# Light and routing stage: a combined transposing sum, another round pattern, an earlier row lookup

## The chip, the cores and the metric

One core of a Trainium2 chip runs the whole program. The metric is the device time of one execution in microseconds (us). Its engines are named PE (TensorE: matrix products), DVE (VectorE), ACT (ScalarE), POOL (GpSimd) and SP (SyncE, which issues most DMAs). Each runs its own instructions in program order and waits for the others on semaphores.

## The reference, cut to what matters

Two transformer layers work on 4 x 2048 tokens of 512 features. The last step of the second layer is a feed-forward stage with routing. All tokens go through a light network; for each of the four sequences 512 tokens are chosen, and only they go through a heavy network as well:

```python
light_out = feed_forward(x, light_gamma, light_w1, light_b1, light_w2, light_b2)     # 512 -> 256 -> 512, gelu
s = jnp.einsum('bnd,d->bn', x, routing_token)
effective_k = min(NUM_HEAVY * FETCH_K_RATIO, n)                                      # 576
scores = coor_descent(s, effective_k, N_ITERS, EPS)                                  # 50 iterations
sel_scores, sel_idx = jax.lax.top_k(scores, NUM_HEAVY)                               # 512 of 2048
...
return light_out + heavy_out

def coor_descent(s, k, n_iters, eps):
    logk = jnp.log(jnp.asarray(k, dtype=s.dtype))
    def step(ab, _):
        a, b = ab
        sb = (s + b) / eps
        a = eps * (logk - jax.scipy.special.logsumexp(sb, axis=-1, keepdims=True))
        b = -jax.nn.relu(s + a)
        return ((a, b), None)
```

One iteration of the descent is, in exponentials, a sum over all tokens of a sequence of min(ex, cap), divided by 576, which is the next cap.

## The kernel before

The program runs stage after stage: attention and experts of the first layer, attention of the second, then the merged light and routing stage (`mixed_phase`), then the heavy stage (`heavy_phase`). Between two stages stands a barrier of all engines.

In `mixed_phase` the light network runs over NG = 16 groups (g0 to g15) of 512 tokens. For a group n, PE computes inner(n,0) and inner(n,1) (24 products of 512 columns), transposes the next group's tokens in four z_turn(n+1,k) blocks, and computes four output blocks in halves: outer(n,0,0), outer(n,1,0), z_turn(n+1,3), outer(n,0,1), outer(n,1,1), then outer(n,2,0), outer(n,3,0) and their second halves. Each product is three matrix instructions, in lines 80 to 82, because every operand is split into a high and a low part. ACT applies gelu (line 2134) and makes the high parts (lines 2114, 2137). DVE makes the low parts, z_low(n+1,k) in line 2050 and split_h(n,f) in line 2055, and adds the output block to the residual in result(n,t), line 2061, into l_xs or c_wide_rows by turns. Two output banks are used by turns, so outer(n,2,0) waits for result(n,0). POOL adds the output bias to the residual rows (line 1826) once SP has loaded them; SP loads group n's rows into the buffer of group n-2 after storing that group's results (lines 1775 and 1777). PE's clock follows its activity and is shown as PEclk.

Beside that, DVE works through the routing: a generator `routing()` whose steps are drawn off by `advance(count)` between DVE's light steps. The list that says how many is `paces(n)`: ten counts for a group, ahead of split_h(n,0), z_low(n+1,0), split_h(n,1), z_low(n+1,1), z_low(n+1,2), result(n,0), result(n,1), z_low(n+1,3), result(n,2), result(n,3). The scores lie 64 in each of 128 partitions, 32 partitions for a sequence. The routing is:

- the descent: 49 iterations in nine rounds (SIZES), one round in each of g0 to g8. An iteration is a step kept (line 1899: min(ex, cap) with an accumulated sum for each partition), and `over_rows`, the sum over the 32 partitions of a sequence. It is three steps: the partial sums are widened to 32 equal columns (line 1856, or 1854 for seven columns), transposed in blocks of 32 x 32 (line 1860) and reduced (line 1864 or 1866). Between two rounds ACT takes a logarithm and two exponentials.
- the threshold: 11 steps over seven candidates each (lower, count, over_rows of seven columns, kind, edge, cand; lines 1916 to 1933), two and three quarters in a group from g9 on.
- ranks and one-hot rows: short steps, then two `spread` and eight `hot` instructions (lines 1995 and 2003).
- the lookup: PE multiplies the one-hot rows (found_rows, 64 matmuls, line 2186) after the inner products of group FOUND_AT, and DVE makes the row numbers (`rowed`). POOL waits for them, after its last bias sum, and gathers the first sequence's 512 rows with four indirect DMAs (line 1831), which the heavy stage starts on.

Four small products for the multiplier na (line 2219) follow group number ROUNDS on PE. The heavy stage starts with 28 transposes that only keep PE running (line 75).

## Time and profile before

| | us |
|---|---|
| runs of the kernel | 3481.9, 3483.58, 3487.2 (median 3483.58) |
| span of the profiled execution | 3488.1 |
| PE busy | 3284.3 (94%) |
| DVE busy | 2760.4 (79%) |
| POOL busy | 1960.9 (56%) |
| ACT busy | 1601.3 (46%) |

The profile shows one execution by the hardware profiler; its span is 4.5 us above the median of the three runs. Times in its views are microseconds from the start of the span, names are those of tiles in the program (l_ is the light stage, h_ the heavy one, c_ shared ones, ps the accumulators in PSUM), and line numbers are those of the kernel. PE is shown apart from its weight loads, PEld. A letter q behind an engine is its sequencer or DMA queue. An arrow to the left shows the engine, tile and line that ended an idle time.

### The profile page before, as it was taken

Reading aid. Unit: us, or ns where it says so; the run is one execution under the profiler, and the core shown is the slowest. Engines: PE = TensorE matmul, PEld = TensorE weight load, DVE = VectorE, ACT = ScalarE, POOL = GpSimd, SP = SyncE. Lnnn points to the kernel's source line nnn. Section 1 sums busy time; section 2 is a strip of 40 time slices with the busy share of each in tenths; the row PEclk is TensorE's granted clock in tenths of the full one; section 3 lists DMA queues with packets and bytes.
Section 4 is the critical chain, followed back from the end, with each engine's and each line's share of the span. In section 5 each row is a group of like instructions: output and inputs, shape, how many; then the busy total and the mean of one; then the engine's idle time right before and its main releaser. Section 6 shows DMA issues by size and latency. Waiting matters only on the chain. (4 is left out here: it accounts for less than half of the span.)

```text
span 3488.1 us, 55342 instructions
## 1 busy us (share of the span) xinstructions
PE 3284.3 (94%) x17324; PEld 2554.2 (73%) x17324; DVE 2760.4 (79%) x5421; ACT 1601.3 (46%) x5459; POOL 1960.9 (56%) x1823
## 2 busy tenths in 40 slices
PE   7999999999879999999999799999999969879998
PEld 5777777777557777777777577777777657668886
DVE  4788888888677777777776489999999777767775
ACT  1767776767421111111111478877888745211111
POOL 1665665665446666666666466666666633332333
PEclk9999999999889999999999899999999989989999
DMA  7345455455465666666666446456555457520111
GB/s 212 100 136 169 134 146 158 133 146 144 127 190 150 160 157 162 167 156 168 164 159 138 119 113 171 134 148 172 148 150 147 119 193 279 212 73 12 21 18 25
DMA packets 284781, 490.97 MB, mean 141 GB/s; under 512 B 54018, under 2 KB 74818, under 8 KB 283778
## 3 DMA queue, kind: packets, MB, share of 16 engines
q1 hardware_dynamic: 243698, 408.87, 38.9%
q0 software_dynamic: 32256, 77.65, 11.7%
q10 hardware_dynamic: 8592, 1.57, 0.3%
q8 instruction: 116, 1.90, 0.2%
q14 instruction: 119, 0.97, 0.1%
HBM read 250.32 MB, written 136.96 MB: 111 GB/s over the span
## 5 line engine op out<-in xcount | busy, mean ns | idle before, releaser
L908 ACT ACTIVATE c_pr<-ps,t_negmax 128x154 f32<-128x154 f32 x1024 | 435.3, 551 | 177.5 <-DVE t_negmax L677 173.9
L908 ACT ACTIVATE t_pr<-ps,t_negmax 128x154 f32<-128x154 f32 x1024 | 435.4, 554 | 106.8 <-DVE t_negmax L677 106.0
L605 POOL TENSOR_TENSOR c_pr<-c_pr,t_inv 128x616 f32<-128x616 f32 x256 | 317.6, 1243 | 239.8 <-DVE t_inv L692 239.6
L605 POOL TENSOR_TENSOR t_pr<-t_pr,t_inv 128x616 f32<-128x616 f32 x256 | 319.0, 1246 | 233.2 <-DVE t_inv L692 232.9
L677 DVE TENSOR_REDUCE t_negmax<-ps 128x4 f32<-128x616 f32 x512 | 404.2, 789 | 46.1 <-PE ps L973 45.5
L700 DVE COPY t_pTm<-ps 128x512 f32<-128x512 f32 x448 | 306.3, 684 | 137.4 <-PE ps L986 137.3
L973 PE MATMUL ps<-t_kst,t_stack 98*128 98x154 f32 x2048 | 354.3, 291 | 17.6 <-DMA t_stack<-t_q_low 9.4
L80 PE MATMUL ps<-e_xT_high,e_wgu_high 128*128 128x512 f32 x768 | 304.4, 396 | 1.4 <-DVE e_xT_low L1489 1.4
L82 PE MATMUL ps<-e_xT_high,e_wgu_low 128*128 128x512 f32 x768 | 305.3, 398 | 0.0
L81 PE MATMUL ps<-e_xT_low,e_wgu_high 128*128 128x512 f32 x768 | 303.3, 395 | 0.0
L973 PEld LDWEIGHTS ps<-t_kst,t_stack 98*128 98x128 f32 x2048 | 280.3, 194 | 29.6 <-issue 14.2
L1599 ACT ACTIVATE e_sig<-ps 128x512 f32<-128x512 f32 x96 | 57.5, 599 | 527.4 <-PE ps L82 527.4
L908 ACT ACTIVATION_READ_ACCUMULATOR t_pr<-ps,t_negmax 128x1 f32 x1024 | 243.3, 238 | 0.0
L908 ACT ACTIVATION_READ_ACCUMULATOR c_pr<-ps,t_negmax 128x1 f32 x1024 | 239.9, 234 | 0.0
L80 PE MATMUL ps<-t_xnT_high,t_wq_high 128*128 128x512 f32 x512 | 221.6, 433 | 19.3 <-ACT t_qT L835 18.6
L2271 POOL TENSOR_TENSOR h_w_low<-c_hw,h_w_high 128x512 fp32r<-128x512 f32 x64 | 89.8, 1403 | 231.5 <-DVE h_w_high L69 231.5
L80 PE MATMUL ps<-t_wo_high,t_oT_high 128*128 128x512 f32 x512 | 218.3, 426 | 0.1
L598 POOL TENSOR_TENSOR t_q_low<-t_qT,t_q_high 128x512 fp32r<-128x512 f32 x128 | 170.6, 1333 | 81.9 <-DVE t_q_high L69 81.9
L1567 DVE TENSOR_TENSOR e_h<-e_sig,ps 128x512 f32<-128x512 f32 x96 | 65.7, 684 | 186.9 <-ACT e_sig L1599 186.9
L985 PEld LDWEIGHTS ps<-ident,t_pr 128*128 128x128 f32 x1024 | 158.4, 206 | 70.3 <-POOL t_pr L605 31.5
L82 PE MATMUL ps<-t_xnT_high,t_wq_low 128*128 128x512 f32 x512 | 203.8, 398 | 0.0
L81 PE MATMUL ps<-t_xnT_low,t_wq_high 128*128 128x512 f32 x512 | 203.7, 398 | 0.0
(376 smaller groups left out, 9382.8 us busy)
## 6 DMA issues: line engine op xcount, KB each, us to landing
t_stack<-t_q_high SPq DMA_DIRECT2D x1016, 64.0 KB, 2.0
c_wgu_in<-in_gate_upT SPq DMA_DIRECT2D x32, 1536.0 KB, 6.4
t_stack<-t_q_low SPq DMA_DIRECT2D x512, 64.0 KB, 2.0
x_dram<-c_wide_rows SPq DMA_DIRECT2D x32, 1024.0 KB, 7.9
c_wd_in<-in_downT SPq DMA_DIRECT2D x32, 768.0 KB, 4.5
t_xbo<-in_x SPq DMA_DIRECT2D x16, 1024.0 KB, 7.0
xw_dram<-t_z SPq DMA_DIRECT2D x16, 1024.0 KB, 5.3
t_xbo<-x_dram SPq DMA_DIRECT2D x16, 1024.0 KB, 10.5
```

The lines of the kernel that those rows point to most:

```text
L80: pe.matmul(out, left[0], right[0], start=start, stop=False)
L81: pe.matmul(out, left[0], right[1], start=False, stop=False)
L82: return pe.matmul(out, left[1], right[0], start=False, stop=stop)
L598: pool.tensor_tensor(qlow[:, n % 2, :], qT[:, n % 2, :], qhigh[:, n % 2, :].bitcast(F32), ALU.subtract).then_inc(s["q_low"], 1)
L605: pool.tensor_tensor(p, p, inv[:, v, :].unsqueeze(1).to_broadcast([P, KEYS, HG]), ALU.mult).then_inc(s["normed"], 1)
L677: dve.tensor_reduce(negmax[:, u, :], flat[:, at:at + HG * APART].rearrange("p (h n) -> p h n", h=HG)[:, :, 0:KEYS], AX, ALU.max, negate=Tr ...
L700: dve.tensor_copy(pTm[:, g % 2, :, t * P:(t + 1) * P], ps[:, 4, :].rearrange("p (h n) -> p h n", h=HG)).then_inc(s["pTm"], 1)
L908: op = act.activation(pr[:, u % 4, :, h], flat[:, col:col + KEYS], ACT.Exp, bias=negmax[:, u, h:h + 1], accum_out=total[:, u, h:h + 1])
L973: mm = pe.matmul(flat[:, at:at + KEYS], stack[:, HG * (g % 2) + h, t * P:(t + 1) * P], kst[:, g, h * KEYS:(h + 1) * KEYS], start=True, sto ...
L985: pe.transpose(ps[:, 4, h * P:(h + 1) * P], pr[:, v % 4, 0:P, h], ident[:])
L1567: dve.tensor_tensor(h[:], sig[:, (FC * q + f) % 2, :], ps[:, b + 1, :], ALU.mult).then_inc(s["h"], 1)
L2271: pool.tensor_tensor(w1[1][:, m % RING], c["hw1"][:, :, f * P:(f + 1) * P], w1[0][:, m % RING].bitcast(F32), ALU.subtract).then_inc(s["w1" ...
```

## The change

`over_rows` becomes one DVE instruction: a reduction that transposes its input in blocks of 32 x 32 first, reading the partial sums as 32 equal columns by a stride of zero. It no longer scales; the factor 1/576 goes into the next kept step, which, from the second iteration of a round on, is a scalar_tensor_tensor instruction with a constant tile `share` in the place of the scalar form, and into ACT's logarithm. The descent runs in seven rounds of seven iterations in g0 to g6, the threshold steps in g7 to g11, the ranks in g11, the one-hot rows in g12 and g13, and found_rows and the row numbers in g14 (FOUND_AT 14 in place of 15). The counts of `paces` are new throughout. At the stage's start five routing steps run ahead of the second product's weight split instead of seven.

```diff
@@ -1696,7 +1696,7 @@
     R = P // B
     C = SEQ // R
     LOGK = math.log(EFF_K)
-    SIZES, CLIP = (6, 6, 6, 6, 5, 5, 5, 5, 5), 20.0
+    SIZES, CLIP = (7,) * 7, 20.0
     ROUNDS = len(SIZES)
     assert sum(SIZES) == ITERS - 1
     DIGIT, WAYS = 3, 8
@@ -1720,7 +1720,7 @@
         sco, sbv, ex, kept = (sb(n, [P, C]) for n in ("sco", "sbv", "ex", "kept"))
         top, smax, na, shift, above, part, cap, lse = (sb(n, [P, 1]) for n in ("top", "smax", "na", "shift", "above",
                                                                                "part", "cap", "lse"))
-        ones, wide, wideT = sb("ones", [P, R]), sb("wide", [P, WAYS - 1, R]), sb("wideT", [P, WAYS - 1, R])
+        ones, wide, wideT, share = sb("ones", [P, R]), sb("wide", [P, 1, R]), sb("wideT", [P, 1, R]), sb("share", [P, C])
         u, below, equal, run, sel, pos, plain = (sb(n, [P, C]) for n in ("u", "below", "equal", "run", "sel", "pos",
                                                                          "plain"))
         digit = sb("digit", [P, STEPS, WAYS], I32)
@@ -1746,7 +1746,7 @@
         block = ctx.enter_context(nc.Block())
         W_IN = 48
         MADE = 3 + 3 * B + 2 + B + 4 + 2
-        FOUND_AT = 15
+        FOUND_AT = 14
 
         @block.sync
         def _(sp):
@@ -1846,25 +1846,11 @@
 
                 dve.wait_ge(s["step"], steps[0])
 
-            def over_rows(columns, out, scale=None, done="step"):
+            def over_rows(columns, out, op=ALU.add):
 
                 linked()
-                v = wide[:, 0:columns.shape[1], :]
-                if scale is None:
-                    link(dve.tensor_copy(v, columns.unsqueeze(2).to_broadcast([P, columns.shape[1], R])))
-                else:
-                    link(dve.tensor_scalar(v[:, 0, :], ones[:], columns, scale, ALU.mult, ALU.mult))
-                yield
-                linked()
-                vT = wideT[:, 0:columns.shape[1], :]
-                link(dve.transpose(vT.rearrange("p w r -> p (w r)"), v.rearrange("p w r -> p (w r)")))
-                yield
-                linked()
-                if done == "step":
-                    link(dve.tensor_reduce(out, vT, AX, ALU.add))
-                else:
-                    dve.tensor_reduce(out, vT, AX, ALU.add).then_inc(s[done], 1)
-                yield
+                return dve.tensor_reduce(out, columns.unsqueeze(2).to_broadcast([P, columns.shape[1], R]), AX, op,
+                                         apply_transpose=True)
 
             def shifted(i):
 
@@ -1882,23 +1868,25 @@
                 dve.wait_ge(s["s_in"], 16)
                 link(dve.tensor_reduce(top[:], sco[:], AX, ALU.max))
                 yield
-                linked()
-                link(dve.tensor_scalar(wide[:, 0, :], ones[:], top[:], None, ALU.mult))
-                yield
-                linked()
-                link(dve.transpose(wideT[:, 0, :], wide[:, 0, :]))
-                yield
-                linked()
-                link(dve.tensor_reduce(smax[:], wideT[:, 0, :], AX, ALU.max))
+                link(over_rows(top[:], smax[:], ALU.max))
                 yield
                 yield from shifted(0)
                 for i in range(ROUNDS):
                     dve.wait_ge(s["exped"], 2 * i + 2)
                     for n in range(SIZES[i]):
                         linked()
-                        link(dve.tensor_scalar(kept[:], ex[:], cap[:], 0.0, ALU.min, ALU.add, accum_out=part[:]))
+                        if n == 0:
+                            link(dve.tensor_scalar(kept[:], ex[:], cap[:], 0.0, ALU.min, ALU.add, accum_out=part[:]))
+                        else:
+                            link(dve.scalar_tensor_tensor(kept[:], share[:], cap[:], ex[:], ALU.mult, ALU.min,
+                                                          accum_out=part[:]))
                         yield
-                        yield from over_rows(part[:], cap[:], 1.0 / EFF_K, "step" if n + 1 < SIZES[i] else "capped")
+                        op = over_rows(part[:], cap[:])
+                        if n + 1 < SIZES[i]:
+                            link(op)
+                        else:
+                            op.then_inc(s["capped"], 1)
+                        yield
                     dve.wait_ge(s["logged"], i + 1)
                     dve.tensor_scalar(na[:], lse[:], shift[:], None, ALU.add).then_inc(s["na"], 1)
                     yield
@@ -1920,7 +1908,8 @@
                     linked()
                     link(dve.tensor_reduce(count[:], lower[:], AX, ALU.add))
                     yield
-                    yield from over_rows(count[:], total[:, 1:WAYS])
+                    link(over_rows(count[:], total[:, 1:WAYS]))
+                    yield
                     linked()
                     link(dve.scalar_tensor_tensor(kind[:], total[:], float(ROUTED), cand[:].bitcast(F32), ALU.is_lt,
                                                   ALU.mult))
...
@@ -2023,6 +2013,7 @@
             dve.tensor_copy(flat[:], ps[0:NT, SIDE, 0:P]).then_inc(s["flat"], 1)
             link(dve.memset(ones[:], 1.0))
             link(dve.memset(plain[:], 1.0))
+            link(dve.memset(share[:], 1.0 / EFF_K))
             link(dve.memset(na[:], math.log(SEQ) - LOGK))
             link(dve.memset(digit[:].bitcast(F32), 0.0))
             linked()
@@ -2063,7 +2054,7 @@
 
             for k in range(DC):
                 z_low(0, k)
-            advance(4 + 3)
+            advance(2 + 3)
             dve.wait_ge(s["w_in"], W_IN)
             high_of(dve, w2[0][:], w2_in[:]).then_inc(s["w_high"], 1)
             dve.wait_ge(s["w_high"], 2)
@@ -2071,13 +2062,14 @@
             def paces(n):
 
                 if n < ROUNDS:
-                    last = 4 if n + 1 < ROUNDS else 1
-                    return (9, 6, 2, 2, 2, 1, 1, 1, 0, last) if SIZES[n] == 6 else (7, 5, 2, 2, 1, 1, 1, 1, 0, last)
-                if n < FOUND_AT - 1:
-                    return 7, 4, 2, 2, 2, 1, 1, 1, 1, 1
+                    return 6, 4, 1, 1, 1, 0, 1, 0, 0, 4 if n + 1 < ROUNDS else 1
+                if n < FOUND_AT - 3:
+                    return 6, 4, 2, 1, 1, 1, 1, 0, 0, 1
+                if n == FOUND_AT - 3:
+                    return 8, 7, 2, 2, 1, 1, 1, 1, 0, 0
                 if n < FOUND_AT:
-                    return 4, 3, 1, 1, 1, 1, 1, 1, 1, 1
-                return 0, 0, 0, 0, 0, 0, 0, 0, 0, 1 if n == FOUND_AT else 0
+                    return 3, 1, 0, 0, 0, 0, 0, 0, 0, 1
+                return 0, 1 if n == FOUND_AT else 0, 0, 0, 0, 0, 0, 0, 0, 0
 
             for n in range(NG):
                 pace = paces(n)
@@ -2121,7 +2113,7 @@
             def logarithm(i):
                 act.preload_act_table_set("natural_log_exp_and_others")
                 act.wait_ge(s["capped"], i + 1)
-                act.activation(lse[:], cap[:], ACT.Ln).then_inc(s["logged"], 1)
+                act.activation(lse[:], cap[:], ACT.Ln, scale=1.0 / EFF_K).then_inc(s["logged"], 1)
 
             for k in range(DC):
                 z_high(0, k)
```

## Rows read from the trace of the kernel before

**Rows 1.** Stretches, cut at group starts: from:to, length, engines' busy us, PEclk, DMA share, GB/s.
```profile
2826.86:2847.91 21.05, 16.69 (x64) 12.25 (x65) 17.61 (x47) 7.78 (x13) 8.84 (x7) 0.84 0.45 159
...
2922.84:2937.69 14.85, 13.63 (x66) 10.48 (x64) 11.11 (x40) 7.79 (x13) 5.74 (x5) 1.00 0.81 288
...
2967.41:2987.66 20.25, 16.25 (x73) 12.42 (x72) 17.28 (x36) 4.66 (x8) 7.62 (x6) 0.92 0.65 239
2987.66:3004.97 17.31, 13.71 (x67) 10.57 (x66) 13.09 (x31) 4.67 (x8) 4.97 (x4) 1.00 0.52 183
...
3021.10:3039.41 18.31, 14.91 (x65) 11.56 (x64) 14.82 (x33) 4.67 (x8) 5.37 (x4) 0.91 0.49 174
...
3054.53:3077.25 22.72, 16.38 (x65) 12.16 (x64) 20.92 (x28) 4.67 (x8) 8.68 (x5) 0.81 0.26 92
3077.25:3092.64 15.39, 14.18 (x113) 10.83 (x111) 6.10 (x11) 2.62 (x4) 0.00 (x0) 0.94 0.19 70
3092.64:3101.66 9.02, 0.00 (x0) 0.03 (x1) 0.00 (x0) 0.00 (x0) 3.95 (x4) 0.69 0.69 233
```

**Rows 2.** Waits, 2740 to 3130: who for whom, us in total, times, longest.
```profile
PEld ps L80 <- DVE l_xs L2061: 20.7, 13, 5.1
```

**Rows 3.** Timeline of g6, DVE and PE: start, us, instruction, idle before and what ended it.
```profile
2930.50 0.69 DVE L2050 TENSOR_TENSOR l_zT_low<-ps,l_zT_high 128x512 fp32r<-128x512 f32 x1 [1.42 <-ACT l_zT_high L2114]
...
2931.57 0.68 DVE L2055 TENSOR_TENSOR l_hT_low<-l_h,l_hT_high 128x512 fp32r<-128x512 f32 x1
...
2932.31 0.50 PE L80 MATMUL ps<-l_w_high,l_hT_high 128*128 128x512 f32 x1 [0.41 <-DVE l_hT_low L2055]
...
2934.05 0.69 DVE L2061 TENSOR_TENSOR l_xs<-ps,l_xs 128x512 f32<-128x512 f32 x1
...
2934.79 0.50 PE L80 MATMUL ps<-l_w_high,l_hT_high 128*128 128x512 f32 x1 [0.81 <-DVE l_xs L2061]
```

**Rows 4.** Timeline of g10, DVE and PE.
```profile
3000.23 1.18 DVE L1925 SCALAR_TENSOR_TENSOR l_kind<-l_total,l_cand 128x8 f32<-128x8 f32 x1
...
3002.07 0.50 PE L80 MATMUL ps<-l_w_high,l_hT_high 128*128 128x512 f32 x1 [2.93 <-DVE l_xs L2061]
```

**Rows 5.** Single lines, whole trace: count: ns smallest/median/largest, first and last start.
```profile
L1856 DVE TENSOR_SCALAR l_wide<-l_ones,l_part x50: 231/241/1259, 2832.3 to 3040.9; 128x32 f32<-128x32 f32 x50
L1860 DVE STREAM_TRANSPOSE l_wideT<-l_wide x61: 200/211/414, 2832.6 to 3041.2; 128x32 f32<-128x32 f32 x50, 128x224 f32<-128x224 f32 x11
L1864 DVE TENSOR_REDUCE l_cap<-l_wideT x40: 174/186/190, 2832.8 to 2962.1; 128x1 f32<-128x32 f32 x40
L1864 DVE TENSOR_REDUCE l_total<-l_wideT x11: 364/386/388, 2972.0 to 3036.9; 128x7 f32<-128x224 f32 x11
L1899 DVE TENSOR_SCALAR_CACHE_REDUCE l_kept<-l_ex,l_cap x49: 261/279/282, 2832.0 to 2962.8; 128x64 f32<-128x64 f32 x49
L1925 DVE SCALAR_TENSOR_TENSOR l_kind<-l_total,l_cand x11: 156/167/1183, 2972.9 to 3039.5; 128x8 f32<-128x8 f32 x11
```

**Rows 6.** Timeline of SP and POOL from g7 to g8: a store, a bias sum.
```profile
2940.12 0.38 SPq L1775 DMA_DIRECT2D out_rows<-l_xs  x1
...
2950.03 5.03 POOL L1826 TENSOR_TENSOR l_xs<-l_xs,l_b 128x512 f32<-128x512 f32 x4 [10.71 <-DMA l_xs<-x_dram]
```

**Rows 7.** Single lines: hot, found_rows and the products for na.
```profile
L2003 DVE TENSOR_TENSOR l_hot<-l_lane,l_pos x8: 1209/1452/1844, 3062.9 to 3077.1; 128x1024 bf16<-128x1024 f32 x8
L2186 PE MATMUL ps<-l_spread,l_hot x64: 176/176/189, 3083.7 to 3085.3; 128*128 128x32 bf16 x64
L2219 PE MATMUL ps<-l_na,l_pick x8: 206/250/271, 2986.8 to 2987.6; 128*128 128x1 f32 x8
```

**Rows 8.** The stage's end: the last gather (timeline), drains of SP and POOL (single lines).
```profile
3096.82 0.95 POOL L1831 DMA_INDIRECT c_xh<-xs_dram,c_heavy_rows  x1 [0.30 <-issue]
...
L1706 SPq DRAIN  x1: 7/7/7, 3093.3 to 3093.3; - x1
L1706 POOLq DRAIN  x1: 6675/6675/6675, 3094.1 to 3094.1; - x1
```

More of the change, by code:

```diff
@@ L1940, in routing @@
                 yield
-                yield from over_rows(part[:], got1[:], 1.0)
+                link(over_rows(part[:], got1[:]))
+                yield
                 linked()
```

## The prediction

> **What bounds the kernel now.** The change touches only the last light stage, so I read that stage by itself. The first view is the table of stretches, cut where TensorE (PE) starts the first product of each group of 512 tokens [rows 1]. There are 16 groups, g0 to g15, from 2826.86 to 3077.25 us, then a tail. Groups g1 to g8 take 119.50 us together, 14.94 each; g6 is typical with 14.85 and full clock. The others are longer: g0 21.05, g9 20.25, g10 17.31, g11 16.13, g12 18.31, g13 15.12, g14 22.72 (each group ends where the next begins). From the end of g15 to the start of the heavy stage at 3101.66 no matmul runs for 9.02 us. In the same rows VectorE (DVE) is busy 17.28 of 20.25 us in g9 and 20.92 of 22.72 in g14, and the clock column falls below 1 just in the groups that wait.
>
> The second view is the waits: PE's weight loads stand 20.7 us behind DVE's sum into l_xs (`result`, line 2061) alone [rows 2]. So DVE sets the pace: it runs in program order, and the routing steps that `advance` puts between its light steps are late for PE. The third view is the timeline of one group, g6 [rows 3]. PE's fifth output block (outer(n,2,0), below "the block") starts at 2934.79, 11.95 us after the group began, after 0.81 us behind result(n,0); an earlier one waited 0.41 us behind split_h(n,1). Without the two waits g6 would take about 13.65; I call 13.75 the floor, since result(n,0) can hide at best down to some 0.1 us.
>
> A check of this reading: in g10 the block starts at 3002.07, 14.41 us after its group, 2.46 later than in g6 [rows 4], and g10 took 17.31, 2.46 more than 14.85. So a group's length is 14.85 plus what the block starts later than 11.95, and I count DVE's steps from z_low(n+1,0) to result(n,0).
>
> **The change part by part.**
>
> *One instruction for three.* Each over_rows was a widening, a transpose and a reduction. For one column these take 0.241, 0.211 and 0.186 us, for seven the reduction 0.386 [rows 5]. The combined instruction is not in the trace. Lower bound: the reduction alone (0.186 and 0.386). Upper bound: transpose and reduction one after the other (0.40, and about 0.8). I take 0.21 and 0.41, the transpose's own size, because the number of elements per lane is that of either one. In a descent iteration this leaves about 0.36 + 0.25 with gaps, 0.6 us, where there were some 1.07.
>
> *Descent groups, now g1 to g6.* Between z_low(n+1,0) at 2930.50 and split_h(n,1) at 2931.57 lie a kept step and a widening [rows 3]; the widening goes, so the split comes 0.27 us earlier. Between split_h and result(n,0) at 2934.05 lie a transpose, a reduction, a kept step and a widening among two z_low; one combined step and a kept step remain: 0.2 less for the first pair, 0.14 less for the widening (the next step does not wait for its end). The block starts 0.6 earlier: 14.25 a group, 85.5 for six.
>
> The new kept step is a two-tensor form instead of a scalar form with an accumulator. Its price is bounded by 0.28 (the old one's largest) below and by what such a form shows in kind, 0.167 median and 1.183 largest, above [rows 5]. The large ones fall where GpSimd (POOL) adds the bias: in g10, where results are done at the group's start, 9.9 us later is 2997.6, and kind took 1.18 us at 3000.23, with PE waiting 2.93 [rows 4, 6]. I take 0.28, because POOL's stretch of 5.03 us begins 9.9 us after the store that SP issues when a group's results are done [rows 6]. In g7 that store comes at 2940.12, 2.4 us into the group, so POOL works from 2.5 us before g8 to 2.5 after its start; with groups 0.6 shorter, to 3.1. The new round starts behind that same last result with one step of the old form, so at most one of the new form meets POOL. DVE idles 1.42 us before z_low(n+1,0) in g6 [rows 3], which covers it.
>
> The Trainium skill (SBUF — State Buffer, Who interferes with whom) says that a VectorE instruction with two SBUF inputs contends with a GpSimd one that reads SBUF, and that the scalar form with an accumulator does not. The trace agrees: 49 old kept steps never passed 0.282 us, while kind reached 1.183 [rows 5]. By that rule the new form brings a stall that the old one did not have; it is the first rival below.
>
> *g0.* DVE is late here: it splits the second product's weights, runs four steps at the start (two remain) and nine before the first split (six remain). PE idles 4.36 us of 21.05 and the clock is 0.84 [rows 1]. I take most of the idle time back and 16.5; POOL's stretch still falls into this group, so the floor is not reached.
>
> *Routing, now g7 to g10.* Each of the 11 steps loses two instructions: six per step instead of eight. Between z_low(n+1,0) and result(n,0) five steps remain of seven, but which they are moves from group to group. Summing the durations, with one POOL delay of 0.4 to 0.9 in each (there results are done early in the group, so POOL starts some 11 us into it, just at these steps): the block starts 1.25, 1.55, 1.05 and 0.95 us later than in g6. With the four small products for na, which stood at the end of g9 for 0.9 us [rows 7] and now follow g7, added to the first: 17.0 + 16.4 + 15.9 + 15.8 = 65.1. Bounds: without any POOL delay 61, with two in each group 69.
>
> *Ranks, hot rows and lookup.* g11 has 23 short steps, 15 of them before z_low(n+1,0), where DVE has time: 15.8, with one delay by POOL. The eight `hot` instructions of 1.452 us [rows 7] lay in g14, six of them among light steps; this made it 22.72 us long. Now they are spread over g12 and g13, mostly ahead of split_h(n,0), beside PE's inner products. g12: floor, 13.7. g13 has three ahead of the split and one right behind: about 0.8 late, 14.6. found_rows moves from g15 to g14: 64 matmuls over 1.6 us [rows 7], 13.7 + 1.6 = 15.3. DVE's wait for them stands ahead of z_low(15,0), which could not start before them anyway, as PE transposes that group after them: nothing. g15 is 15.39 to the end of the last sum. Of found_rows' 1.6 only some 0.7 comes back (bounds 0 and 1.6), since it covered a wait for split_h(15,1); 0.8 more for the slow clock after g14's long wait (0.94 over the stretch) and 0.4 for the three index operations, of kind's size, ahead of the last sum: 13.5.
>
> *Tail.* SP stood at the barrier at 3093.3, but POOL's drain ran from 3094.1 for 6.675 us, to 3100.8 [rows 8]: it waits for the four row gathers, which follow the row numbers (3.95 us of POOL in the last stretch of [rows 1]; the last one is issued at 3096.82). The barrier behind it takes 0.86. Now the numbers are there 8 us into g14. POOL takes them behind the bias of group 15, which starts about 12.6 us into g14 and ends 2.5 us into g15; gathers of 5 us and a drain of 3 end at 10.5, 3.7 us before the end of g15. So SP is late next, and the tail is 0.7 + 0.86 = 1.55 instead of 9.02. If POOL's cover is gone, up to 7.5 come back. The heavy stage keeps its start: its 28 warming transposes run first in both.
>
> *Sum.* Before, from 2826.86 to 3101.66: 274.80. After: 16.5 + 85.5 + 65.1 + 15.8 + 13.7 + 14.6 + 15.3 + 13.5 + 1.55 = 241.55. That is 33.25 us less. On the profiled span of 3488.1 it gives 3454.9; the median of the runs, 3483.58, lies 4.5 below that span, and less 33 it gives 3450.5. One memset more ahead of g0 (0.1 us) lies beside PE's transposes and costs nothing.
>
> **The rivals.**
>
> *POOL takes part of it back.* If the load behind the store comes later, or the shorter groups move POOL's 5 us further into the next group, three of the two-tensor kept steps lie in it and each waits up to 1.2 us: 3.6 less the 1.4 of idle time, 2.2 us a group and 13 for six. One more delay in each routing group adds 4. Against: by [rows 6] the groups' shortening moves POOL by 0.6 us only. Time: 3450.5 + 17 = 3467.5 at worst, about 3460 with half of it.
>
> *The routing groups run smoother.* If no delay by POOL falls on the five steps and g0 reaches 15, the gain grows by 4 + 1.5, and the clock in g13 and g14 stays up: 3444. For it: g13 before, with short steps only, took 15.12.
>
> *The gather still ends last.* If POOL comes to the gathers late in g15, the tail stays near 9: 3458. The margin of 3.7 us speaks against it.
>
> *Slower: the combined instruction is no pipeline.* If it takes D longer than I took, each descent group pays D in front of result(n,0) and, once five D pass the idle 1.4 us, five more; the routing groups some 8 D in all. 14 D + 30 D - 8.5 = 33 gives D = 0.94: from about 1.15 us for a single column on, over five times the transpose, the kernel is slower; at 1.5 us the time is about 3499. Against: of transpose and reduction together the medians are 0.40 [rows 5].
>
> *It doesn't do what it says:* the stage turns out to be held by the loads, and shorter DVE work changes nothing. POOL's sums end well before result needs them, so I give it little: 3480.
>
> **How the numbers follow.** Forecast 0.56, POOL takes part back 0.14, smoother 0.16, late gather 0.08, slower 0.03, no effect 0.03. The range 3440 to 3466 leaves out the slow and the no-effect cases and the far ends of the rest. Faster by over 0.2% (7 us, about what a measurement of this kernel can tell from no change) 0.94, within it 0.03, slower 0.03.
>
> **What would show it.** Right: the combined instruction near 0.2 us and 0.4 us; kept steps near 0.28 with few long ones; g1 to g6 near 14.25 with both PE waits shrunk; g12 to g14 below 15.5 with no wait over 2 us; POOL's drain ended before SP's at the barrier, and the heavy stage starting some 33 us earlier. Wrong: kept steps of 1 us ahead of split_h, routing groups over 17, gathers ending after the last sum, or a clock below 1 in groups that had 1.

## The result, and the profile after

The changed kernel takes 3454.21 us (median of four runs, 3450.63 to 3458.57) against 3483.86 before (four runs by now): a ratio of 0.9909 with a 95% interval of 0.9896 to 0.9923, 29.65 us less. The forecast was 3450.5, in a range of 3440 to 3466.

The two profiled executions differ by more: their spans are 3488.1 and 3451.3, so 36.8, and 7.1 of that is not in the medians. A span is some 1.8 shorter than the time of the same execution (3451.3 for 3453.09), so the execution profiled after lay 1.1 below its median; the time of the one before is not on record, and with the same 1.8 it was about 3489.9, an estimate, 6.0 above its median and above all four runs. All of the 36.8 lies in the stage: it starts at 2826.86 before and 2827.34 after, and from the heavy stage's first warming transpose to the end it is 386.4 and 385.9. The stage itself, measured as in the prediction, fell from 274.80 to 238.04, where 241.55 was forecast. So the stage is what the rest of this text compares.

The table has, for every kernel that follows, the lengths of the groups in its profiled execution, cut as in [rows 1] (the last column but one is g15 with the tail). Each row is one execution.

| kernel | g0 | g1–g6 | g7–g10 | g11 | g12 | g13 | g14 | g15 + tail | stage |
|---|---|---|---|---|---|---|---|---|---|
| before | 21.05 | 89.78 | 67.28 | 16.13 | 18.31 | 15.12 | 22.72 | 24.41 | 274.80 |
| forecast | 16.5 | 85.5 | 65.1 | 15.8 | 13.7 | 14.6 | 15.3 | 15.05 | 241.55 |
| after | 16.27 | 85.27 | 63.09 | 15.87 | 13.70 | 13.90 | 14.94 | 15.00 | 238.04 |
| instr_only | 14.98 | 85.25 | 60.74 | 15.46 | 17.90 | 17.52 | 22.59 | 24.23 | 258.67 |
| place_only | 20.99 | 95.64 | 69.93 | 16.16 | 13.73 | 15.62 | 14.95 | 15.00 | 262.02 |
| late_lookup | 16.80 | 85.25 | 63.24 | 16.33 | 13.71 | 13.93 | 13.71 | 23.91 | 246.88 |
| sum_x2 | 18.76 | 88.17 | 68.92 | 16.27 | 13.70 | 13.81 | 14.94 | 15.01 | 249.58 |
| sum_x5 | 24.04 | 118.58 | 77.05 | 16.25 | 13.71 | 14.70 | 14.95 | 15.01 | 294.29 |
| share_psum | 14.29 | 85.25 | 62.91 | 16.28 | 13.69 | 14.13 | 14.96 | 15.03 | 236.54 |
| no_bias_sum | 14.30 | 85.24 | 62.15 | 15.35 | 13.71 | 13.69 | 14.94 | 15.01 | 234.39 |
| moved_steps | 15.65 | 82.18 | 57.99 | 13.70 | 15.71 | 15.50 | 14.95 | 15.01 | 230.69 |
| moved_steps_2 | 14.74 | 82.18 | 59.58 | 14.92 | 13.70 | 14.77 | 14.94 | 15.02 | 229.85 |

The stretches of the changed kernel, with the columns of [rows 1] (g0, g1, g10, g11 to g15, tail):

```profile
2827.34:2843.61 16.27, 13.71 (x64) 10.56 (x65) 14.70 (x36) 7.78 (x13) 8.17 (x7) 1.00 0.55 201
2843.61:2857.82 14.21, 13.64 (x65) 10.48 (x64) 9.91 (x36) 7.78 (x13) 3.06 (x3) 1.00 0.60 222
...
2976.63:2991.97 15.34, 13.64 (x66) 10.50 (x65) 12.40 (x28) 4.66 (x8) 3.37 (x4) 1.00 0.60 216
2991.97:3007.84 15.87, 13.78 (x65) 10.46 (x64) 13.71 (x36) 4.66 (x8) 7.68 (x6) 1.00 0.53 199
3007.84:3021.54 13.70, 13.57 (x66) 10.52 (x65) 11.02 (x16) 4.66 (x8) 3.18 (x3) 1.00 0.63 231
3021.54:3035.44 13.90, 13.76 (x66) 10.55 (x65) 12.69 (x16) 4.66 (x8) 4.44 (x4) 1.00 0.63 224
3035.44:3050.38 14.94, 14.86 (x130) 12.03 (x129) 8.82 (x15) 4.77 (x8) 6.84 (x5) 1.00 0.41 145
3050.38:3063.92 13.54, 11.88 (x49) 8.59 (x47) 5.03 (x8) 2.62 (x4) 6.59 (x7) 1.00 0.48 156
3063.92:3065.38 1.46, 0.00 (x0) 0.03 (x1) 0.00 (x0) 0.00 (x0) 0.00 (x0) 1.00 0.42 164
```

Three things are to be seen. The granted clock is 1.00 in every stretch, where [rows 1] has 0.81 to 0.94 in g0, g9, g12, g14 and g15 (g10 waited too and had 1.00); so PE is busy 13.71 us in g0 instead of 16.69 for the same 64 instructions, and part of those groups' loss was not the wait but the slower work around it. DVE's busy time in g0 still exceeds PE's, 14.70 to 13.71. The tail has no POOL in it any more.

PE's weight loads, in the waits of the light stage (who for whom, us in total, times, longest; compare [rows 2]):

```profile
PEld ps L80 <- DVE c_wide_rows L2052: 10.1, 15, 2.2
PEld ps L80 <- DVE l_hT_low L2046: 9.4, 14, 2.0
PEld ps L80 <- DVE l_xs L2052: 9.2, 14, 1.5
```

Before, the other two stood at:

```profile
PEld ps L80 <- DVE c_wide_rows L2061: 15.4, 16, 2.8
PEld ps L80 <- DVE l_hT_low L2055: 13.3, 16, 1.7
```

result(n,t) writes l_xs and c_wide_rows by turns, so the two belong together: 36.1 us before, 19.3 after. The longest behind l_xs fell from 5.1 to 1.5. Single lines (count: ns smallest/median/largest, first and last start):

```profile
L1852 DVE TRANSPOSE_TENSOR_REDUCE l_cap<-l_part x49: 196/211/215, 2832.1 to 2925.8; 128x1 f32<-128x32 f32 x49
L1852 DVE TRANSPOSE_TENSOR_REDUCE l_total<-l_count x11: 402/405/413, 2933.9 to 2987.4; 128x7 f32<-128x224 f32 x11
L1881 DVE SCALAR_TENSOR_TENSOR l_kept<-l_share,l_cap,l_ex x42: 274/284/1340, 2832.4 to 2924.4; 128x64 f32<-128x64 f32 x42
L1904 DVE TENSOR_TENSOR l_lower<-l_u,l_cand x11: 615/625/1583, 2931.6 to 2985.1; 128x448 f32<-128x448 f32 x11
L1914 DVE SCALAR_TENSOR_TENSOR l_kind<-l_total,l_cand x11: 145/166/1234, 2934.3 to 2988.3; 128x8 f32<-128x8 f32 x11
L1993 DVE TENSOR_TENSOR l_hot<-l_lane,l_pos x8: 1211/1216/1933, 3011.0 to 3035.5; 128x1024 bf16<-128x1024 f32 x8
```

The combined instruction takes 0.211 us for one column and 0.405 for seven: for one column the transpose's own 0.211 [rows 5], the reduction comes free with it. The new kept step has the old median, 0.284 against 0.279 [rows 5], and a new largest of 1.340.

One descent group, g4 from 2886.25, by the timeline of DVE and PE:

```profile
2893.91 0.69 DVE L2041 TENSOR_TENSOR l_zT_low<-ps,l_zT_high 128x512 fp32r<-128x512 f32 x1 [0.95 <-ACT l_zT_high L2106]
...
2897.55 0.50 PE L80 MATMUL ps<-l_w_high,l_hT_high 128*128 128x512 f32 x1 [0.42 <-DVE l_xs L2052]
```

The wait behind split_h of [rows 3] (0.41) is gone. The block starts 11.30 us into the group, 0.65 earlier than the 11.95 of before, and still waits 0.42 behind result(n,0). DVE idles 0.95 ahead of z_low(n+1,0) here. In g1 to g6 this idle time is 0.75 to 1.56; before it was 0.75 to 1.42 in g1 to g8, so the 1.42 of [rows 3] is the largest of those and not a typical one.

The end of the stage, POOL's timeline and the drains (line 1706):

```profile
3047.98 5.04 POOL L1826 TENSOR_TENSOR c_wide_rows<-c_wide_rows,l_b 128x512 f32<-128x512 f32 x4 [8.10 <-DMA c_wide_rows<-x_dram]
...
3057.22 0.95 POOL L1831 DMA_INDIRECT c_xh<-xs_dram,c_heavy_rows  x1 [0.30 <-issue]
...
L1706 POOLq DRAIN  x1: 7927/7927/7927, 3053.1 to 3053.1; - x1
...
L1706 SPq DRAIN  x1: 7/7/7, 3064.5 to 3064.5; - x1
```

POOL's drain ends at 3061.0, 3.5 us before SP stands at the barrier; in [rows 8] it ended 7.5 after SP. The bias sum for g15 ends 2.64 us into that group.

### The profile page after: what moved, and what is told of

Read it like the earlier page. It is cut to its first block and busy times, and to the rows that moved or that the text cites. A ratio compares the mean times of both kernels' runs of the same rounds, so it can differ in the third digit from the quotient of the medians.

```text
span 3451.3 us, 55197 instructions
## 1 busy us (share of the span) xinstructions
PE 3272.4 (95%) x17324; PEld 2547.9 (74%) x17324; DVE 2736.2 (79%) x5290; ACT 1594.3 (46%) x5449; POOL 1959.3 (57%) x1823
## 3 DMA queue, kind: packets, MB, share of 16 engines
q10 hardware_dynamic: 8592, 1.57, 0.3%
```

## The experiments

Theory: DVE's steps ahead of PE's output blocks set a group's length; the shorter sum and the new places each give a part, the earlier lookup takes the gathers from the end, and DVE's two-operand steps lose only little to POOL. Rivals: the gain belongs to one part alone; POOL's contention is what remains; the combined instruction's price hardly matters.

### The instruction without the new places, and the new places without the instruction

instr_only puts the old rounds and the old places of the ranks, the hot rows and the lookup back under the new sum (cut to two lines):

```diff
-    SIZES, CLIP = (7,) * 7, 20.0
+    SIZES, CLIP = (6, 6, 6, 6, 5, 5, 5, 5, 5), 20.0
-        FOUND_AT = 14
+        FOUND_AT = 15
```

The counts cannot be the old ones, since a sum is one step now; for a round of six they are (5, 3, 1, 1, 1, 0, 1, 0, 0, 4).

> Combined instruction and two-tensor kept step alone: nine rounds (6,6,6,6,5,5,5,5,5), hot rows among the light steps of g14, lookup in g15 as before the change. Stage = first product of g0 to first warming transpose of the heavy stage: 274.80 us before, 238.04 after. Theory (the instruction shortens descent and threshold groups; placement of the hot rows and of the lookup is worth the rest by itself): g1 to g8 14.2 each, g9 to g12 63, g14 stays near 22, tail 9.0; stage 255 (251 to 259), some 19 us under before and 17 over after. Rival (the instruction carries nearly all of the gain, placement follows for free): stage under 245. Rival (placement carries nearly all): stage over 268.

Measured: 3469.91 us, ratio 0.9956 (0.9938 to 0.9973); stage 258.67. Its eight descent groups g1 to g8 took 14.20 to 14.22, and g14 22.59 and the end 24.23 stayed as before. g13 took 17.52, longer than the 15.12 of before.

place_only keeps the new rounds and places, and the new kept step with its two inputs, and puts the three instructions of a sum back, one behind the other (cut):

```diff
-                return dve.tensor_reduce(out, columns.unsqueeze(2).to_broadcast([P, columns.shape[1], R]), AX, op,
-                                         apply_transpose=True)
+                    link(dve.tensor_scalar(v[:, 0, :], ones[:], columns, None, ALU.mult))
+                ...
+                link(dve.transpose(vT.rearrange("p w r -> p (w r)"), v.rearrange("p w r -> p (w r)")))
+                linked()
+                return dve.tensor_reduce(out, vT, AX, op)
```

> The new rounds, counts and lookup of the change, but each sum over rows is again widening, transpose and reduction, issued back to back at the place where the combined instruction stands. Theory: 0.49 us more for each one-column sum and 0.9 for each seven-column one; a descent group has one of them ahead of result(n,0) and five where DVE idles about 2 us: 14.7 to 15.4 instead of 14.21; routing groups 16.5 to 17.5; g12 to g15 and the tail as after. Stage 248 (244 to 253). Rival (the instruction carries nearly all of the gain): over 262. Rival (it is worth nothing once the work is placed well): under 241.

Measured: 3476.87 us, ratio 0.9971 (0.9959 to 0.9984); stage 262.02, outside what I expected. g12, g14, g15 and the tail are those of the whole change, and g13 is 1.7 longer; but the descent groups became slower than before the change: 95.64 for six, against 89.78 for the same g1 to g6 before. g1 is the longest of them, 17.77 at a granted clock of 0.90. The timeline of PE in g4 (15.56), of place_only:

```profile
2904.90 0.66 PE L2159 MATMUL ps<-ident,l_z 128*128 128x128 f32 x4 [0.25 <-DVE l_zT_low L2048]
...
2908.32 0.50 PE L80 MATMUL ps<-l_w_high,l_hT_high 128*128 128x512 f32 x1 [0.95 <-DVE l_xs L2059]
...
2909.54 0.50 PE L80 MATMUL ps<-l_w_high,l_hT_high 128*128 128x512 f32 x1 [0.25 <-DVE l_xs L2059]
```

PE waits for z_low(n+1,0), for result(n,0) and for result(n,1); the last is a wait that the prediction did not count. In g4 to g6 DVE has no idle time left ahead of z_low(n+1,0): a round of seven iterations in one group is too long there with three instructions to a sum. In g1 to g3 it still idles 0.32 to 0.57. The prediction's formula, with D = 0.50 (0.75 us from the widening's start to the next kept step, against 0.25 from the combined instruction's), gives 14.21 + 0.50 + (5 × 0.50 − 1.4) = 15.81 a group, and g2 to g6 took 15.25 to 15.79. I had not applied it to this kernel. That it comes near is luck: the section on the longer sum shows that it charges too little ahead of the results and too much ahead of z_low(n+1,0).

The four stages make a square: the instruction is worth 16.1 with the old places (274.80 − 258.67) and 24.0 with the new ones (262.02 − 238.04); the places 12.8 with three instructions and 20.6 with one. The parts are not additive: each is worth 7.9 more with the other. That fits rounds of seven that pay only once a sum is short (place_only's six groups are longer than before), but the corners are not pure: both kernels have the new kept step, and place_only's g0 has a kept step of 1.31 us beside POOL.

### The lookup back in g15

```diff
-        FOUND_AT = 14
+        FOUND_AT = 15
```

with the counts of g11 to g13 kept in their groups, and the row numbers behind result(15,2).

> The changed kernel with the lookup moved back to g15 and the row numbers behind result(15,2). Theory: POOL's gathers start after the last sums and its drain ends the stage: tail 9.0 instead of 1.5; g14 13.7 instead of 14.9, g15 14.2 to 15: stage 245.5 (244 to 247), 7 to 8 us over the changed kernel. Rival (the gathers are hidden anyway, the tail is a barrier's own cost): stage within 2 us of 238.

Measured: 3464.07 us, ratio 0.9934 (0.9917 to 0.9951); stage 246.88. g14 fell by 1.23, the end grew by 8.91. The drains of late_lookup:

```profile
L1706 SPq DRAIN  x1: 7/7/7, 3069.1 to 3069.1; - x1
L1706 POOLq DRAIN  x1: 7016/7016/7016, 3069.9 to 3069.9; - x1
```

As in [rows 8], POOL's drain starts when SP already stands there and runs 7 us more. So the earlier lookup is worth 7.7 net (8.91 less 1.23), and the end that it saves is this drain's.

### A longer sum

sum_x2 issues the combined instruction twice, sum_x5 five times, which lengthens a sum of one column by D = 0.25 and 0.98 us (sum_x5's edit, cut):

```diff
+                for _ in range(4):
+                    linked()
+                    link(dve.tensor_reduce(out, columns.unsqueeze(2).to_broadcast([P, columns.shape[1], R]), AX, op,
+                                           apply_transpose=True))
```

> The changed kernel with each combined instruction issued twice: D = 0.25 us more for a one-column sum, 0.44 for a seven-column one. The prediction's formula, 14 D + max(0, 30 D - 8.5), gives 3.5 us: stage 241.5 (240 to 244), a descent group 14.21 + 0.25 = 14.46 (idle time ahead of z_low(n+1,0) covers the other four). Rival, drawn from place_only (DVE as a whole is the bound, nothing is covered): 7 D a group, 15.9, stage over 252.

> The changed kernel with each combined instruction issued five times: D = 0.98 for one column, 1.77 for seven. The formula gives 14 D + 30 D - 8.5 = 34.6: stage 272.7, about the 274.8 of before; this is the break-even that the prediction put at 1.15 us a sum. place_only suggests that g0 and g1 pay more than the formula has: 270 to 285. If the break-even is far wrong, the stage is under 260 or over 295.

Measured: sum_x2 3464.28 us, ratio 0.9927 (0.9906 to 0.9947), stage 249.58; sum_x5 3504.79, ratio 1.0043 (1.0027 to 1.0059), so slower than before, stage 294.29. Both cost more than expected, and both stages lie outside what I expected. Timelines of sum_x2 in g4 (from 2888.02), then of PE in g3 of sum_x5 (from 2887.14):

```profile
2895.68 0.69 DVE L2044 TENSOR_TENSOR l_zT_low<-ps,l_zT_high 128x512 fp32r<-128x512 f32 x1 [0.35 <-ACT l_zT_high L2109]
...
2899.58 0.50 PE L80 MATMUL ps<-l_w_high,l_hT_high 128*128 128x512 f32 x1 [0.68 <-DVE l_xs L2055]
```

```profile
2897.31 0.66 PE L2156 MATMUL ps<-ident,c_z_first 128*128 128x128 f32 x4 [1.69 <-DVE l_zT_low L2045]
...
2901.20 0.50 PE L80 MATMUL ps<-l_w_high,l_hT_high 128*128 128x512 f32 x1 [1.42 <-DVE c_wide_rows L2056]
2902.87 0.51 PE L80 MATMUL ps<-l_w_high,l_hT_high 128*128 128x512 f32 x1 [0.72 <-DVE c_wide_rows L2056]
```

In sum_x2 the block waits 0.68 instead of 0.42, which is the D that the formula charges; but all six descent groups grew by 0.46 to 0.49. In sum_x5 the second wait can be seen: a sum also lies between result(n,0) and result(n,1), and outer(n,3,0) waits for the latter. So a descent group pays 2 D, not D.

The descent groups of sum_x5 are not alike: 17.94 to 20.74. Two stretches of sum_x5, g3 and g4, with the columns of [rows 1]:

```profile
2887.14:2905.08 17.94, 13.96 (x65) 10.47 (x64) 15.38 (x63) 7.78 (x13) 5.03 (x4) 1.00 0.64 235
2905.08:2925.32 20.24, 16.20 (x65) 11.71 (x64) 16.70 (x64) 7.78 (x13) 4.97 (x4) 0.83 0.56 209
```

Only g3 has the granted clock at 1.00; the other five have 0.83 to 0.93, and PE is busy 15.2 to 16.2 us in them instead of 13.96. In g1, g2 and g4 one kept step of 1.29 to 1.38 us, beside POOL, lies ahead of result(n,0) as well. g3 lost 3.73 to the changed kernel's 14.21: 1.96 for the two D, and 1.8 because z_low(n+1,0) starts 9.46 us into the group instead of 7.65. So of the five D ahead of it (4.9) about 3.1 were covered, where the formula had 1.4. The idle time ahead of z_low(n+1,0) was not all: without POOL's sums DVE also idles 1.13 ahead of split_h(n,0), and 1.57 ahead of z_low(n+1,0) (no_bias_sum, below). With 2 D and a cover of 3.1, sum_x2 should lose 0.50 a group and place_only 1.00. sum_x2 lost 0.49 at most, g3 of place_only 1.04. Its g2 lost 1.52: a widening ahead of result(2,1) took 0.72 beside POOL instead of 0.24, which is the rest. In its g4 to g6 `sbv`, the step that adds the shift to the scores, took 0.94 to 1.19 us beside POOL, against 0.25 without POOL's sums, and that used up the cover.

Of the 56.25 us of sum_x5 over the changed kernel, 33.3 lie in these six groups, 7.8 in g0, which the formula left out, and 14.3 in g7 to g11, whose sums of seven columns grew by 1.77 each and for which it had 7.8. A straight line through the two stages reaches 274.80 at D = 0.66, an estimate: the change would have lost from a sum of about 0.87 us on, not 1.15.

### The constant operand out of POOL's way

share_psum keeps the constant of the kept step in an unused part of a PSUM bank (cut):

```diff
-                            link(dve.scalar_tensor_tensor(kept[:], share[:], cap[:], ex[:], ALU.mult, ALU.min,
+                            link(dve.scalar_tensor_tensor(kept[:], ps[:, SIDE, 512 - C:512], cap[:], ex[:], ALU.mult, ALU.min,
```

> The changed kernel with the constant tile of the kept step in PSUM, so that the step has one SBUF tensor input. Theory (two SBUF inputs contend with POOL's bias sums, as the Trainium skill's SBUF page says, but idle time hides it in g1 to g6): no kept step over 0.4 us where some took up to 1.34; g0 shorter by 0.3 to 1.0, g1 to g6 the same 14.21; stage 237.3. Rival (the long kept steps have another cause): some stay over 1 us. Rival (they cost time): g1 to g6 under 14.0 each.

Measured: 3451.99 us, ratio 0.9904 (0.9888 to 0.9921); stage 236.54. The kept line of share_psum:

```profile
L1881 DVE SCALAR_TENSOR_TENSOR l_kept<-ps,l_cap,l_ex x42: 274/282/285, 2829.7 to 2920.5; 128x64 f32<-128x64 f32 x42
```

No kept step is long any more, and g1 to g6 stay at 85.25, so the long ones there cost nothing. g0 is 1.98 us shorter (I had said 0.3 to 1.0), but this is not the kept step's price alone. In g0 of the changed kernel:

```profile
2835.69 0.85 DVE L1881 SCALAR_TENSOR_TENSOR l_kept<-l_share,l_cap,l_ex 128x64 f32<-128x64 f32 x1
...
2836.47 1.75 DVE L2046 TENSOR_TENSOR l_hT_low<-l_h,l_hT_high 128x512 fp32r<-128x512 f32 x1
...
2838.28 0.50 PE L80 MATMUL ps<-l_w_high,l_hT_high 128*128 128x512 f32 x1 [1.79 <-DVE l_hT_low L2046]
```

PE waits 1.79 behind split_h(0,1), which itself ran 1.75 beside POOL's sum (from 2835.17) instead of 0.69. moved_steps and moved_steps_2, below, have the constant in PSUM and the same counts in g0, and took 15.65 and 14.74 there, with that split at 1.34 and 1.13; instr_only, with the constant in SBUF, took 14.98. late_lookup, whose g0 is the changed kernel's, took 16.80. So g0 depends on what POOL's sum happens to meet, and the rival "POOL takes part of it back" is a true mechanism, but one execution of each can't tell how much of the 1.98 the constant's place gives. The medians of this kernel and the changed one differ by less than their runs spread.

no_bias_sum leaves out the output bias: in the place of POOL's sums it has a one-column write each (cut):

```diff
-                    pool.tensor_tensor(xs[q][:, t, :], xs[q][:, t, :], b2[:], ALU.add).then_inc(s["xb2"], 1)
+                    pool.memset(idle[:, TG * n + t:TG * n + t + 1], 0.0).then_inc(s["xb2"], 1)
```

> The changed kernel without POOL's sums of the output bias (a memset of one element for each stands in their place; the bias is left out of the light result). Theory (POOL's delays cost only in g0 and g7 to g11): g0 14.3 as with the tile in PSUM, g1 to g6 14.21 as they were, g7 to g11 each 0.4 to 1.0 shorter, no kind, lower or hot instruction over 1.3 times its median; stage 232 (230 to 234). Rival (POOL costs nothing on the path): 236 or more. Rival (POOL is what holds the routing groups): each under 14.3, stage under 228.

Measured: 3445.73 us, ratio 0.9874 (0.9854 to 0.9893); stage 234.39, just outside what I expected. Lines of no_bias_sum:

```profile
L1905 DVE TENSOR_TENSOR l_lower<-l_u,l_cand x11: 615/624/627, 2925.5 to 2979.4; 128x448 f32<-128x448 f32 x11
L1915 DVE SCALAR_TENSOR_TENSOR l_kind<-l_total,l_cand x11: 145/166/169, 2927.3 to 2982.5; 128x8 f32<-128x8 f32 x11
L1994 DVE TENSOR_TENSOR l_hot<-l_lane,l_pos x8: 1211/1215/1219, 3004.7 to 3029.1; 128x1024 bf16<-128x1024 f32 x8
```

Every long one is gone: kind 0.169 at most for 1.234, lower 0.627 for 1.583, hot 1.219 for 1.933. So POOL's sums are their cause. They stretch a step with one input, too, in the kernel before as well. Here is `sbv` in before, the changed kernel and no_bias_sum:

```profile
L1876 DVE TENSOR_SCALAR l_sbv<-l_sco,l_shift x9: 254/648/1199, 2828.6 to 2953.2; 128x64 f32<-128x64 f32 x9
L1862 DVE TENSOR_SCALAR l_sbv<-l_sco,l_shift x7: 255/786/1345, 2827.8 to 2915.3; 128x64 f32<-128x64 f32 x7
L1863 DVE TENSOR_SCALAR l_sbv<-l_sco,l_shift x7: 254/255/256, 2825.1 to 2910.5; 128x64 f32<-128x64 f32 x7
```

Without the sums the stage falls by 3.65 only, of which 1.97 in g0, 0.94 in g7 to g10 and 0.52 in g11. What keeps g7 to g10 at 15.5 should then be the steps' own time at their places.

### Fewer steps between z_low(n+1,0) and the results

If that is so, moving steps to where DVE has time should help, with every group's work unchanged. moved_steps (which keeps the constant in PSUM, too; cut to the counts):

```diff
-                    return 6, 4, 1, 1, 1, 0, 1, 0, 0, 4 if n + 1 < ROUNDS else 1
+                    last = 4 if n + 1 < ROUNDS else 1
+                    return (8, 6, 0, 0, 0, 0, 0, 0, 0, last) if n else (6, 4, 1, 1, 1, 0, 1, 0, 0, last)
-                    return 6, 4, 2, 1, 1, 1, 1, 0, 0, 1
+                    return 7, 6, 0, 0, 0, 0, 0, 0, 2, 2
-                    return 8, 7, 2, 2, 1, 1, 1, 1, 0, 0
+                    return 9, 8, 0, 0, 0, 0, 0, 1, 3, 2
```

> A version meant to be better: the constant tile in PSUM, and no routing step left between z_low(n+1,0) and result(n,1): counts 8, 6, 0, ... in g1 to g6, 7, 6, 0, ..., 2, 2 in g7 to g10, 9, 8, 0, ..., 1, 3, 2 in g11. Theory (the length of a group is set by DVE's steps from z_low(n+1,0) to result(n,0), and there is 2 to 2.5 us of idle time ahead of it): g1 to g6 at the floor of 13.75, g7 to g10 14.0 to 14.6 (the first plus 0.9), g11 14.3; stage 226 (224 to 230), some 12 us under the changed kernel, median 3442 to 3444. Rival (DVE's whole time is the bound in the routing groups, moving steps only moves the wait): g7 to g11 stay over 15, stage over 232.

Measured: 3445.28 us, ratio 0.9874 (0.9858 to 0.9891); stage 230.69, a little outside the 224 to 230 that I expected. g1 to g6 take 13.69 to 13.71, the floor; g7 to g10 fall by 5.1 and g11 by 2.2; but g12 and g13 grow by 2.0 and 1.6. DVE at the end of g11 of moved_steps, POOL beside it, and PE's wait in g12:

```profile
2996.74 1.51 DVE L1972 TENSOR_TENSOR l_past<-l_pos,l_tile_edge 128x320 f32<-128x320 f32 x1
2998.28 1.40 DVE L1976 TENSOR_TENSOR l_tile_hot<-l_past 128x256 bf16<-128x256 f32 x1
...
2994.12 5.28 POOL L1826 TENSOR_TENSOR l_xs<-l_xs,l_b 128x512 f32<-128x512 f32 x4 [7.17 <-DMA l_xs<-x_dram]
...
3005.62 0.48 PE L80 MATMUL ps<-l_w_high,l_hT_high 128*128 128x512 f32 x1 [1.68 <-DVE l_hT_low L2046]
```

Two of the moved steps now run beside POOL's sum, and the long `spread` and `hot` behind them reach into g12. moved_steps_2 shares the last six steps of g11 out again:

```diff
-                    return 9, 8, 0, 0, 0, 0, 0, 1, 3, 2
+                    return 9, 8, 2, 2, 0, 0, 0, 0, 1, 1
```

> The kernel of moved_steps, but the six steps of g11 that followed result(11,0) are shared out again: two ahead of split_h(11,1), two ahead of z_low(12,1), one each ahead of the last two results. In moved_steps g12 and g13 took 15.71 and 15.50 us, where 13.70 and 13.90 stood with the change as it is. Theory A: that is the four late steps of g11, two of which (past, tile_hot) ran 1.4 to 1.5 us each beside GpSimd's bias sum and pushed the first spread and hot instructions of g12 ahead of its first weight split. By it g12 falls to 13.7 to 14.2 and g13 to 13.9 to 14.5, and g11 grows by the four steps now ahead of the fifth output block, 1.2 us, to about 14.9: stage 228 (227 to 229.5), where moved_steps had 230.69. Theory B: it is the phase of GpSimd's bias sum against the shorter groups, which the steps of g11 do not set: g12 and g13 stay above 15 each, and the stage comes to 231 to 232.

Measured: 3442.45 us, ratio 0.9869 (0.9852 to 0.9887); stage 229.85. The same two steps, and PE's wait in g13, in moved_steps_2:

```profile
2990.80 0.48 DVE L1972 TENSOR_TENSOR l_past<-l_pos,l_tile_edge 128x320 f32<-128x320 f32 x1
2991.32 0.42 DVE L1976 TENSOR_TENSOR l_tile_hot<-l_past 128x256 bf16<-128x256 f32 x1
...
3018.01 0.47 PE L80 MATMUL ps<-l_w_high,l_hT_high 128*128 128x512 f32 x1 [0.74 <-DVE l_hT_low L2046]
```

They take 0.48 and 0.42 ahead of POOL's sum, which starts at 2992.75. g12 is back at 13.70 and g11 at 14.92, as theory A had it; the stage is just outside its 227 to 229.5, and g13 keeps 0.74 of its wait and 14.77, between the two theories. The stage gains only 0.84 net, since g7 and g9 came out 0.9 and 1.0 longer than in moved_steps with the same counts; why, one profile of each can't tell. The stage is 8.2 us shorter than the changed kernel's. The two medians lie 11.8 apart, but they were not measured side by side: the kernel before took 3483.86 beside the one and 3489.22 beside the other, and the two ratios, 0.9909 and 0.9869, are 14 us apart. The difference from moved_steps is within their spread.

## Why the prediction was right, point by point

- **What bounds.** Right: DVE's order sets the groups. instr_only, place_only and both longer sums moved the groups with PE's products unchanged, through the waits that the prediction read and one that it did not, behind result(n,1).
- **The instruction** (0.21 and 0.41): 0.211 and 0.405. The bound from the elements per lane, the transpose's own size, was the right one to choose.
- **Descent groups** (14.25): 14.21. The block came 0.65 earlier for a forecast of 0.6. instr_only, with rounds of six and five, gave the same 14.21, so it is no longer the number of iterations that holds them but the steps left ahead of result(n,0), as moved_steps with none of them shows.
- **The kept step** (0.28, one at most meeting POOL in a group): right for g1 to g6. In g0 the step was 0.85 and 0.61, and the split behind it 1.75, which was in my 16.5 as "POOL's stretch still falls into this group"; that 16.27 came so near is in part luck, since late_lookup, with the same g0, took 16.80, and the other kernels with one combined instruction to a sum took 14.29 to 15.65. The Trainium skill (SBUF — State Buffer, Who interferes with whom) says that a VectorE instruction with two SBUF inputs contends with a GpSimd one that reads SBUF; share_psum (0.285 at most) and no_bias_sum (0.285 too) agree with it from either side. The prediction priced only the two-input steps; sbv, with one, was stretched to 1.2 already before.
- **Routing** (65.1): 63.09. The mis-sized term: I put one POOL delay of 0.4 to 0.9 into each group, 1.6 to 3.6 in all; without POOL's sums the four lose 0.94 together, and their 62.15 is over the 61 that I had as the bound without a delay. What is left above the floor is mostly the steps' places, since moved_steps, with POOL's sums as they were, has 57.99. The part of the rival "smoother" that this was came out at 2.0 of its 4.
- **g12, g13, g14** (13.7, 14.6, 15.3): 13.70, 13.90, 14.94. The three hots ahead of the split in g13 cost 0.2 over g12; I had 0.8 for them.
- **g15 and tail** (13.5 + 1.55): 13.54 + 1.46. In g15 PE now idles 0.76 ahead of one output block, until split_h(15,1) is done: the wait that found_rows had covered; and the clock is 1.00 where it was 0.94, both as forecast. SP is next, 3.5 us behind POOL's drain where 3.7 was forecast. late_lookup shows the other case.
- **The slower rival.** Its mechanism is real, its point of decision was too high: D = 0.66, an estimate, rather than 0.94. Its price was wrong in several places: result(n,1) and g0 left out, the routing groups at about half of what they cost, no loss to a slower clock, and in the other direction a cover of 1.4 where about 3.1 were free. It didn't decide here because D was zero.
- **From the stage to the time.** The stage gained 3.5 more than forecast, the median 3.6 less (29.65 for 33.25). So the time came out near the forecast in part by luck. Outside the stage the two profiled executions agree within 0.5 on either side, so no mechanism there accounts for the 7.1; the execution before was a long one by its estimated time, and which part of it was long stays open. In the nine kernels of the experiments, each run beside the kernel before, the gain of the medians and that of the profiled stage differ by 0.2 to 4.1.

## What to carry to other kernels

Count the steps of the pacing engine between the moments that the bound engine waits for, every such moment and not the first alone, and all its idle time ahead of each, and price a change by the wait that it moves; here shortening a step and moving it were worth more together than apart. A term that agrees in one group can agree by chance: compare every group, and those with the clock at the same level. Where a step must become a two-operand form, ask what the other engine is doing at that time, and think of putting a constant operand elsewhere (in PSUM it kept the step short here, though the time it gave is not clear of noise). Read the ends of all drains at a barrier: the last one is the tail, and earlier input for it is worth just the margin to the next.

## What the runs showed of the hardware

- A VectorE reduction that transposes and takes its columns by a stride of zero cost no more than the transpose alone: 0.211 us for 128x32, against 0.211, and 0.405 for 128x224, against 0.406 on average, where the reduction by itself took 0.386 [rows 5].
- A scalar_tensor_tensor with an SBUF constant stretched from 0.284 to 1.340 us beside POOL's sum; with the constant in PSUM it never passed 0.285. Of plain two-input operations, past took 0.48 ahead of such a sum and 1.51 beside it, and tile_hot 0.42 and 1.40 (moved_steps_2, moved_steps).
- A tensor_scalar with one SBUF input (sbv) was stretched as well: 0.254 to 1.345 us with POOL's sums, 0.254 to 0.256 without. The scalar form with an accumulator never passed 0.282 [rows 5].
- POOL's drain at the end of a block ended 2.9 us after the issue of the last of four gathers (3058.17 to 3061.0), and 3.0 and 3.3 after it in before and late_lookup, wherever they stood; that it waits for them is drawn from this.
